# Two transformer blocks with window attention: perceptron tokens transposed twice, last channels transposed once in row halves, another slot order

**Trace summary.** The page is one execution under the profiler, slowest core; times in us unless marked ns, Lnnn a source line. Parts: engine busy times, 40 slices in busy tenths (PEclk is TensorE's granted clock), DMA queues, the critical chain, the costliest instruction groups (busy, mean ns, idle before and its releaser), DMA issues.

```text
span 103.5 us, 2259 instructions; the slowest of 8 cores (100.8 to 103.5 us)
## 1 busy us (share of the span) xinstructions
PE 90.8 (88%) x898; PEld 76.3 (74%) x898; DVE 56.0 (54%) x146; ACT 44.9 (43%) x94; POOL 39.8 (38%) x61
## 2 busy tenths in 40 slices
PE   5999797797869886999889999999987898979990
PEld 5986696565537774899879989998855547958990
DVE  5765956976745438300656179694690244781011
ACT  0530861074677005446157275503659753054410
POOL 0298529999959995000340000060023500350000
PEclk9999999999999999999999999859999999999999
DMA  2999999999994000000000000000000000000002
GB/s 54 234 59 208 138 254 290 294 322 214 258 393 169 9 0 0 0 6 0 0 0 3 0 6 0 6 0 0 0 6 3 0 0 0 6 0 0 0 0 76
DMA packets 3382, 7.79 MB, mean 75 GB/s; under 512 B 682, under 2 KB 1706, under 8 KB 3372
## 3 DMA queue, kind: packets, MB, share of 16 engines
q1 hardware_dynamic: 2398, 5.65, 23.7%
q0 software_dynamic: 608, 1.41, 5.2%
q10 hardware_dynamic: 366, 0.59, 2.4%
HBM read 7.45 MB, written 0.20 MB: 74 GB/s over the span
## 4 chain that ended last, share of the span: by engine, by line
PE 47%; DMA 15%; POOL 14%; DVE 8%; SPq 7%; issue 4%; ACT 2%; POOLq 1%; DVEq 0%
DMA RWf<-in_rw 12%; PE banks L1058 8%; SPq L269 7%; PE banks L1047 7%; POOL WL L705 5%; PE banks L973 5%; POOL RW L727 4%; PE banks L932 4%; PE banks L880 4%; PE banks L1065 3%; DMA X<-in_x 3%; PE banks L858 3%; PE banks L825 3%; POOL W L719 3%; POOL rstd L674 2%
## 5 line engine op out<-in xcount | busy, mean ns | idle before, releaser
L1065 PE MATMUL banks<-ones 128*128 128x128 f32 x162 | 24.1, 296 | 1.0 <-DVE ones L463 1.0
L1065 PEld LDWEIGHTS banks<-ones 128*128 128x128 f32 x162 | 22.1, 209 | 1.7 <-DVE ones L463 1.0
L598 ACT ACTIVATE PT<-banks 128x452 f32<-128x452 f32 x24 | 12.1, 547 | 9.9 <-PE banks L973 9.7
L382 DVE TENSOR_REDUCE smax<-banks 128x4 f32<-128x784 f32 (+1 forms) x12 | 13.0, 1095 | 3.9 <-PE banks L932 3.8
L674 POOL TENSOR_TENSOR rstd<-veps,half 128x1 f32<-128x1 f32 x8 | 4.3, 552 | 21.6 <-DVE veps L309 21.6
L546 ACT ACTIVATE XG<-banks,consts 128x128 f32<-128x128 f32 (+1 forms) x8 | 3.5, 454 | 15.7 <-PE banks L820 15.7
L973 PE MATMUL banks<-QP,KP 64*128 64x196 f32 (+1 forms) x48 | 7.1, 308 | 2.5 <-DVE mT L402 1.5
L1058 PE MATMUL banks<-W,GT 128*128 128x192 f32 x48 | 9.1, 325 | 0.0
L664 ACT ACTIVATE GT<-banks,consts 128x256 f32<-128x256 f32 x12 | 5.7, 473 | 7.8 <-PE banks L1047 7.3
L460 DVE TENSOR_TENSOR Y<-banks,XB 128x192 f32<-128x192 f32 x4 | 1.4, 357 | 13.8 <-PE banks L1058 13.8
L1047 PE MATMUL banks<-XH,WH 128*128 128x256 f32 x24 | 7.7, 329 | 0.9 <-DVE XH L438 0.7
(11 more groups left out here) (126 smaller groups left out, 189.3 us busy)
## 6 DMA issues: line engine op xcount, KB each, us to landing
W<-in_w SPq DMA_DIRECT2D x2, 768.0 KB, 15.4
W<-in_w SPq DMA_DIRECT2D x2, 576.0 KB, 17.3
bias<-in_bias SPq DMA_DIRECT2D x2, 384.0 KB, 13.1
WH<-in_w POOLq DMA_DIRECT2D x1, 768.0 KB, 16.9
RW<-in_rw POOLq DMA_DIRECT2D x2, 224.0 KB, 11.8
RWf<-in_rw SPq DMA_DIRECT2D x2, 224.0 KB, 16.9
WP<-in_wproj SPq DMA_DIRECT2D x2, 192.0 KB, 11.8
WQ<-in_wqkv ACTq DMA_DIRECT2D x1, 288.0 KB
```

The source lines that it names most:

```text
L382: v.tensor_reduce(maxima_cols(smax[t][l], i // 2), banks[:, k:k + 2, 0:2 * keys].rearrange("p q (h k) -> p q h k", h=2), AX, ALU.max, nega ...
L598: a.activation(PT[:, h, :], bank[ST_BANKS[h]][:, 0:SROW], ACT.Exp).then_inc(p_exp, 1)
L1065: mm(bank[k][:, at:at + P], ones[:], ones[:], start=True, stop=True)
```

**Timings so far.**

- time before, median of 2 runs: 107.59 us (107.13 to 108.05)
- profiled execution: time, span of its slowest core: 105.3 us, 103.5 us
- spans of the 8 cores: 100.8 to 103.5 us
- granted TensorE clock, slowest core and the others: 0.984; 0.999 to 1.000
- TensorE matmul, busy: 90.8 us (88%)
- VectorE, ScalarE, GpSimd, busy: 56.0, 44.9, 39.8 us
- chain that ended last, by engine: TensorE 47%, DMA 15%, GpSimd 14%, VectorE 8%, SyncE's queue 7%

**Reference program.**

```python
h = layer_norm(x)                                  # 256 tokens an image, 192 channels
q, k, v = split(window_partition(h) @ w_qkv + b_qkv)
a = softmax(q @ k.T * hd ** -0.5 (+ rel_h + rel_w))  # 4 windows an image, padded with zeros
x = x + gamma_1 * (window_unpartition(a @ v) @ w_proj + b_proj)
h = layer_norm(x)
x = x + gamma_2 * (gelu(h @ w_fc1 + b_fc1) @ w_fc2 + b_fc2)
```

**Patch.** The tokens of the perceptron are transposed into two sets of PSUM banks: ScalarE writes the rounded high part from one (`high_tokens`), VectorE the exact tokens from the other, and subtracts. The last 64 channels of both tiles come as one block of 256 columns. `hidden` runs the first three blocks step by step together. At the end of attention the last 64 channels of both tiles are held beside each other (`ON2`), so that one transpose puts tile 0 into rows 0 to 63 and tile 1 into rows 64 to 127; the projection then takes 64 rows of either half. VectorE copies the outputs of the first two groups, ScalarE those of the third. The slots of the scores, the order of the products around them, the banks of the hidden blocks and the numbers of fillers are others. The inverse deviation of both tiles is one instruction. Layer 1's weights are split behind layer 0's second norm instead of ahead of it, half of the rows of the position table `RWf` are loaded, ahead of `WQ`, and `WH` of layer 1 is issued later.

```diff
-WARM = {"load": (14, 0), "qkv": (2, 1), "stack": (2, 2), "scores": (3, 0), "rel": (0, 2), "pads": (0, 2), "tokens": (0, 4), "early": (5, 0),
-        "outputs": (1, 1), "normalised": (2, 2), "proj": (1, 1), "norm": (11, 11), "hidden": (3, 2),
+WARM = {"load": (14, 0), "qkv": (2, 1), "stack": (2, 2), "scores": (3, 0), "rel": (0, 2), "pads": (0, 2), "tokens": (0, 3), "early": (5, 0),
+        "outputs": (1, 1), "normalised": (0, 0), "proj": (1, 1), "norm": (12, 12), "hidden": (1, 1),
         "next": (9, 0)}
...
         rden = each("rden", [P, GROUPS, 2, GROUP])
-        ON = sb("ON", [P, 2, C])
+        ON, ON2 = sb("ON", [P, 2, P]), sb("ON2", [P, 2, C1])
         ONT = sb("ONT", [P, 2, NT])
...
         STACK_BANKS = ((4, 5, 6), (7, 0, 1))
-        SLOTS, S_SLOT, ST_SLOT = ((0, 1), (4, 5), (2, 3)), (0, 1, 2, 0, 0, 1), (1, 2, 2, 0, 1, 2)
+        SLOTS, S_SLOT, ST_SLOT = ((0, 1), (4, 5), (2, 3)), (0, 1, 2, 0, 0, 2), (1, 2, 1, 0, 1, 2)
         O_BANK, OT_BANK, MT_BANK = (7, 7, 3), 6, 6
         S_BANKS = [k for slot in S_SLOT for k in SLOTS[slot]]
         ST_BANKS = [k for slot in ST_SLOT for k in SLOTS[slot]]
         ONT_BANK, PROJ_BANK = 2, (0, 1)
-        H_BANKS, DOWN_BANK = (1, 2, 3, 5, 6, 7), (4, 0)
+        XH_BANK, X1_BANK, XH1_BANK = (2, 4), 5, 3
+        H_BANKS, DOWN_BANK = (1, 6, 2, 7, 3, 5), (4, 0)
         N_STACK = len(STACK_BANKS[0])
...
                 if l:
+                    for r in (RB, ST + RB):
+                        load("rw", RWf[r:r + RB], d["rw"][RB:ST])
+                    load("pad", PADf[:], d["padr"])
                     load("wq1", WQ0[l][:], d["wqkv1"][0:P])
                     load("wq1", WQ1[l][:], d["wqkv1"][P:C + 1])
-                    for r in (0, ST):
-                        load("rw", RWf[r:r + ST], d["rw"])
-                    load("pad", PADf[:], d["padr"])
                 load(f"wp{l}", WP[l][:], d[f"wproj{l}"])
...
                     v.bn_aggr(mv[k][:, t, :], stats[k][:, t, :]).then_inc(n_aggr, 1)
-                for t in range(2):
-                    dve.wait_ge(n_aggr, 2 * k + t + 1)
-                    v.tensor_scalar(veps[k][:, t:t + 1], mv[k][:, t, 1:2], EPS[k // 2], None, ALU.add).then_inc(n_veps, 1)
-                for t in range(2):
-                    dve.wait_ge(n_rstd, 2 * k + t + 1)
+                dve.wait_ge(n_aggr, 2 * k + 2)
+                v.tensor_scalar(veps[k][:], mv[k][:, :, 1], EPS[k // 2], None, ALU.add).then_inc(n_veps, 1)
+                dve.wait_ge(n_rstd, k + 1)
+                for t in range(2):
                     v.tensor_scalar(xn[k][:, t, :], src[:, t, :], mv[k][:, t, 0:1], rstd[k][:, t:t + 1],
...
+            def outputs(l, g):
+                dve.wait_ge(av_mm, GROUPS * l + g + 1)
+                v.tensor_copy(OT[:, g, :], bank[O_BANK[g]][:, 0:NT]).then_inc(o_put_dve, 1)
             def normalise(l, g):
...
                 dve.wait_ge(rden_done, n + 1)
-                v.tensor_tensor(ON[:, :, GC * g:GC * g + GC].rearrange("p t (h d) -> p t h d", d=HD), o[:, :, :, 0:HD],
+                to = ON2[:] if g == 2 else ON[:, :, GC * g:GC * g + GC]
+                v.tensor_tensor(to.rearrange("p t (h d) -> p t h d", d=HD), o[:, :, :, 0:HD],
                                 rden[l][:, g].unsqueeze(3).broadcast_to([P, 2, GROUP, HD]), ALU.mult)\
                     .then_inc(on_done, 1)
             def normalised_rows(l, k):
-                rows = C1 if k else P
+                n = P if k else NT
                 dve.wait_ge(on_mm, 2 * l + k + 1)
-                v.tensor_scalar(ONT[0:rows, k, :], bank[ONT_BANK][0:rows, 0:NT], b_v[0:rows, l, k:k + 1], None,
-                                ALU.add).then_inc(on_put, 1)
+                v.tensor_scalar(ONT[:, k, 0:n], bank[ONT_BANK][:, 0:n], b_v[:, l, k:k + 1], None, ALU.add)\
+                    .then_inc(on_put, 1)
...
                     affine(l, k, 0, t, P).then_inc(xg_dve, 1)
+                dve.wait_ge(n_x1T, 2 * l + 2)
+                v.tensor_scalar(XG[k][0:C1, 1, :], bank[X1_BANK][0:C1, 0:NT], ln[0:C1, l, 1, 2:3], ln[0:C1, l, 1, 3:4],
+                                ALU.mult, ALU.add).then_inc(xg_last, 1)
                 dve.wait_ge(xg_dve, 2 * k + 2)
-                v.tensor_copy(XH[l][:, 0, :], XG[k][:, 0, :]).then_inc(xh_dve, 1)
-                dve.wait_ge(xh_dve, l + 1)
+                dve.wait_ge(xh_first, 2 * l + 2)
                 v.tensor_tensor(XL[l][:], XG[k][:, 0, :], XH[l][:, 0, :].bitcast(F32), ALU.subtract).then_inc(xl_done, 1)
-                dve.wait_ge(xh_act, l + 1)
+                dve.wait_ge(xg_last, l + 1)
+                dve.wait_ge(xh_last, l + 1)
                 v.tensor_tensor(XH[l][C1:P, 1, :], XG[k][0:C1, 1, :], XH[l][0:C1, 1, :].bitcast(F32), ALU.subtract)\
...
                         maxima(0, k)
-                        if k in (2, 4, 5):
-                            limited_rows((2, 4, 5).index(k))
+                        if k in (2, 3, 5):
+                            limited_rows((2, 3, 5).index(k))
+                    outputs(0, 0)
                     padded_maxima_first()
                 else:
                     for n in range(N_REL):
                         relative_low(n)
                         if n in (1, 3):
                             put_stack(1, 1, n - 1)
+                    maxima(1, 0)
                     padding_maxima()
-                    maxima(1, 0)
+                    maxima(1, 1)
                     padding_limits()
-                    for k in range(1, PAIRS):
+                    padded_maxima(0)
+                    for k in range(2, PAIRS):
                         maxima(1, k)
-                        if k == 1 or k % 2 == 0:
+                        if k % 2 == 0:
                             padded_maxima(k // 2)
-                        if k == 4:
-                            padding_exp_sums()
+                    padding_exp_sums()
+                    outputs(1, 0)
+                outputs(l, 1)
                 normalise(l, 0)
...
+            def high_tokens(l):
+                for t in range(2):
+                    act.wait_ge(n_xT, 4 * l + 2 + t + 1)
+                    a.activation(XH[l][:, 0, P * t:P * t + P], bank[XH_BANK[t]][:, 0:P], ACT.Identity,
+                                 scale=ln[:, l, 0, 2:3], bias=ln[:, l, 0, 3:4]).then_inc(xh_first, 1)
+                act.wait_ge(n_x1T, 2 * l + 2)
+                a.activation(XH[l][0:C1, 1, :], bank[XH1_BANK][0:C1, 0:NT], ACT.Identity,
+                             scale=ln[0:C1, l, 1, 2:3], bias=ln[0:C1, l, 1, 3:4]).then_inc(xh_last, 1)
             def high_part(l, t, keys):
...
-            def outputs(l, g):
-                act.wait_ge(av_mm, GROUPS * l + g + 1)
-                copy(OT[:, g, :], bank[O_BANK[g]][:, 0:NT]).then_inc(o_put, 1)
+            def last_outputs(l):
+                act.wait_ge(av_mm, GROUPS * l + GROUPS)
+                copy(OT[:, GROUPS - 1, :], bank[O_BANK[GROUPS - 1]][:, 0:NT]).then_inc(o_put_act, 1)
...
                         maxima_rows(h // GROUP + 1)
-                    if l and h in (4, 7, 9):
-                        padding_exp((4, 7, 9).index(h))
-                    if l == 0 and h == 8:
+                    if l and h in (5, 8, 10):
+                        padding_exp((5, 8, 10).index(h))
+                    if l == 0 and h == 9:
                         padding_exp_first()
-                    if h in (5, 10, 11):
-                        outputs(l, (5, 10, 11).index(h))
+                last_outputs(l)
                 load_table(ACT.Gelu)
-                k = 2 * l + 1
-                affine(l, k, 1, 0, C1)
-                affine(l, k, 1, 1, C1)
-                act.wait_ge(xg_act, 2 * k + 2)
-                copy(XH[l][0:C1, 1, :], XG[k][0:C1, 1, :]).then_inc(xh_act, 1)
+                high_tokens(l)
                 for j in range(MT):
...
             def inverse_deviation(k):
-                for t in range(2):
-                    pool.wait_ge(n_veps, 2 * k + t + 1)
-                    g_.tensor_tensor(rstd[k][:, t:t + 1], veps[k][:, t:t + 1], half[:], ALU.pow).then_inc(n_rstd, 1)
+                pool.wait_ge(n_veps, k + 1)
+                g_.tensor_tensor(rstd[k][:], veps[k][:], half[:].broadcast_to([P, 2]), ALU.pow).then_inc(n_rstd, 1)
+                pool.wait_ge(n_xn, 2 * k + 2)
...
                 g_.dma_start(RW[r:r + ST], d["rw"]).then_inc(in_["rh"], 16)
-            g_.dma_start(WH[1][:], d["w11"]).then_inc(in_["wh1"], 16)
             for r in (0, ST):
                 g_.dma_start(HT[r:r + ST], d["hot"]).then_inc(in_["hot"], 16)
             g_.dma_start(EYE[:], d["eye"]).then_inc(in_["eye"], 16)
+            g_.dma_start(WH[1][:], d["w11"]).then_inc(in_["wh1"], 16)
             pool.wait_ge(low[1], 2)
...
             split_tables()
-            split_fc1(1)
             inverse_deviation(1)
             perceptron_bias(0)
+            split_fc1(1)
             inverse_deviation(2)
...
+            def transpose_twice(l):
```

(137 more changed lines are left out.)

**Outcome.** Change in run time: -3.5%.

The changed kernel takes 102.99 us (median of 11 runs), the kernel before 107.23 us beside it. The ratio is 0.9649 with a 95% interval of 0.9587 to 0.9711: faster by 3.5%. Times are medians of all executions, while the ratios, and the spans in the table of the experiments, leave out executions that ran over 1.5% above the fastest of their kernel or had one die over 1% longer at a lower clock, so a ratio is not the quotient of two times.

The account below looks back on a forecast made before the run. The prediction took waits at layer 0's second norm, the hidden products and the end of attention as the limit: 1.1 + 1.4 + 1.0 + 1.2 = 4.7 us, of which 3.8 kept, giving 103.8 us, range 102.0 to 105.6.

Parts of the forecast that it names:

- GpSimd's order at the norm: Layer 0's second norm: splitting layer 1's weights behind it removes VectorE's wait for the raising, some 1.1 us gained.
- a way to lose: Thinner fillers lower TensorE's clock at a perceptron while the moved subtraction disturbs VectorE's splitting: 109 us; slower by over 2%, 0.04.
- The norm itself: Raising both tiles in one instruction gives little elsewhere, since the first tile's normalisation ran beside the second raising.
- The hidden products: Perceptron: nine products instead of three run before the last low part; six moved forward, 0.7 us a layer, 1.4 in all.
- The end of attention: Both layers: fewer fillers, one transpose, half-width eviction, about 0.5 us a layer; output copies, value products and slots, 1.2 us.
- The first half: End of attention: two fillers removed, one transpose, half the eviction's columns, 64-row products may overlap; about 0.5 us a layer.
- The second half: Attention: VectorE's output copies, earlier value products and new slots cut TensorE's 1.3 us wait; 1.0 to 1.5 us, both layers.

**Why the prediction was right in its size and wrong in its reasons.**

**The outcome.** 103.8 us was forecast, with a range of 102.0 to 105.6 us, and 102.99 us measured. The forecast added up work saved on the path of one core, 4.7 us, and kept 3.8. A core that kept full clock saved 1.4 us. That the size came out is luck: the changed loads, which the forecast left out, gave the rest.

**The main cause.** The saved work counts only together with the changed loads: half of the position table `RWf`, loaded ahead of other weights, and layer 1's rounded perceptron weights issued later. The ratios to the kernel before, all with GpSimd's old order, are:

| | loads as before | loads as changed |
|---|---|---|
| kernel before | 1 | 0.9868 |
| with all else of the change | 1.0145 | 0.9587 |

Without the loads all the changed work on TensorE, VectorE and ScalarE gains nothing (107.37 us), although its cores at full clock span 98.8 us instead of 101.65 us; with them the kernel takes 102.98 us, 4.4 us less. The loads alone bring the kernel before from 106.98 to 105.02 us.

What the loads do on GpSimd is shown. Before, the table landed so late on four of eight cores that GpSimd stood idle 1.25 to 1.94 us ahead of splitting it. On these cores VectorE began layer 0's second normalisation 3.03 to 3.41 us behind the start of the residual sum, on the other four 2.10 to 2.11 us behind it: the late table costs 0.9 to 1.3 us there. In the changed kernel the table lands at 19.0 to 25.1 us, at least 4.8 us before its split, and no core has the gap.

This hold-up is about the 1 us that the loads alone took off the slowest core of the kernel before, and smaller than 4.4 us. The rest goes with cores whose granted clock fell. In the executions that the ratios use, and counting every core of each, a mean clock of 0.985 or less is found on 7 of 16 cores without the loads and on 2 of 32 with them. In the kernel before it is 15 of 88 in one set of runs and 14 of 32 in another, with the loads alone 3 of 64. How the loads keep the clock up is not shown.

**GpSimd's order at the norm (forecast 1.1 us gained).** The forecast read VectorE's wait of 1.72 us on the slowest core and put it down to the weight split ahead of the raising (GpSimd's power that gives the inverse deviation). This holds only where the table was late. On the four cores without the gap the raising itself waited 0.89 to 0.91 us for VectorE's variances, so the split held nothing up. The step also left the price of the move out of its sum. The moved split stands beside VectorE's low parts (the tokens less their rounded part), and the last of them grew from 0.42 to 1.93 us, with TensorE waiting 1.3 us for it. The forecast named this disturbance only as a way to lose. Moved alone in the kernel before, the split made it slower, 108.76 us (ratio 1.0252); held until the low parts were done, it gave a core at full clock 1.5 us back. In the changed kernel the order is worth nothing that was measured: 102.98 us with the old order.

The Trainium skill, "SBUF — State Buffer", section "SBUF: two separate sides", says that VectorE and GpSimd share a pair of ports as an exclusive lock. A VectorE instruction with two inputs in SBUF contends there with a GpSimd instruction that reads SBUF: whichever starts first holds the pair for its whole length, and the other blocks. The trace agrees in kind: a subtraction of 0.42 us with both inputs in SBUF took 1.5 us longer beside weight splits of about 2 us each.

**The norm itself (forecast: little).** This held, but as two effects that cancel. The two normalisations fell from 1.16 to 0.67 us, since GpSimd no longer raises or adds beside them. In return they begin 0.30 us later (2.38 instead of 2.08 us behind layer 1's residual sum), since one raising of about 0.7 us now serves both tiles, and the way from them to the last low part grew by 0.1 us, where VectorE's third affine stands in place of the copy. From the residual sum to the last low part layer 1 gained 0.1 us.

**The hidden products (forecast 0.7 us a layer).** The mechanism was right and the term twice too large (its six products at 0.14 us each would even be 0.84 us). From the last low part to the first result layer 1 took 7.30 us before and 6.95 us after on cores at full clock, 0.35 us gained. Six products were moved ahead, but the next ones, of the second perceptron matrix, need the first GELU: TensorE stops behind eleven hidden products until the GELU of 0.48 us is done, about 0.55 us that the trace shows as a new wait. In layer 0 the stretched low part turned the gain into a loss of 1.2 us (7.23 to 8.44 us).

**The end of attention (forecast 0.5 us a layer for the transpose, 1.2 us in all for output copies and slots).** The first half held: in layer 1, from the end of the first projection to the residual sum, 1.93 us became 1.37 us. The fillers and the shorter eviction (0.49 to 0.36 us) did it. The 64-row products do overlap, as the forecast thought possible, but this gained nothing on the path: both tiles' products went from 0.92 to 0.60 us, while the residual sum waits for the first tile alone, whose products took 0.60 us before. On core 0, before and after:

```profile
85.85 0.92 PE L1031 MATMUL banks<-WP,ONT 64*128 64x192 f32 x4 [0.34 <-DVE ONT L422]
84.97 0.60 PE L1063 MATMUL banks<-WP,ONT 64*128 64x192 f32 x4 [0.22 <-DVE ONT L430]
```

The second half failed. VectorE's copies did remove TensorE's wait for ScalarE (1.3 us), but the value products that used to stand between two transposes of outputs now stand ahead of both, and the second transpose waits for VectorE's division: 1.9 to 2.9 us of new wait in both layers together. Layer 1 from its input to the residual sum gained 0.7 us in all, so about 0.15 us are left for all of that.

**What stays open.** Why the clock fell on the slow cores of the changed kernel without the loads is not known, since none of the executions of about 107 us was traced. That a late table makes the clock fall is not shown either: in the traces of the kernel before, of the kernel before with the loads and of the changed kernel, where the clock of a slowest core fell to half it did so elsewhere. It fell at 15 to 18 us, behind 2.35 and 1.94 us in which TensorE waited for ScalarE and ScalarE for a late load of ones, or at 66 to 71 us in layer 1, where TensorE was busy throughout ahead of it. Only with the split moved alone did it fall to half in layer 0's perceptron. The edits of the loads (half the rows, the earlier place, the later issue of the other weights) were run together, and which of them counts is not known. The 107.37 us of the changed kernel without the loads rest on four executions, one of which took 140.03 us.

**What to carry to other kernels.**

When the slowest of several cores sets the time, look at all cores before summing a path: a wait read on one core may not exist on the others. A queue in order, as GpSimd's here, hands one late load to everything behind it, and here the work saved elsewhere did not show until the loads were changed. Before moving vector work of GpSimd off one wait, see which VectorE instructions it will stand beside in its new place. Behind a gain on TensorE, look for the next engine that its products wait for.

**What the runs showed of the hardware.**

An instruction of VectorE took about five times as long beside GpSimd's splits: 0.42 us became 1.93 us, 0.37 us became 1.92 us, and a rounded copy of 0.29 us became 1.39 us; two normalisations went from 0.67 to 1.16 us beside small GpSimd instructions. The granted clock fell behind a stretch in which TensorE was busy 1.27 of 3 us, to 0.66 and 0.77 of full speed in the next two stretches of 3 us, and hidden products then followed each other every 0.21 instead of 0.12 us. On another core it fell to 0.57 behind 3 us in which TensorE was busy throughout. Products of 64 rows in the two halves of the rows ran beside each other: four took 0.60 us instead of 0.92 us.
